# First layer norm of the third layer done inside the second layer's loop, with one group norm pass at its end

## The chip, the cores and the metric

The kernel runs on one core of one Trainium2 chip. The time is the device time of one launch in microseconds (us). Three runs of the kernel before took 1208.77, 1209.16 and 1212.43 us; the median is 1209.16. Five engines work side by side, each through its own list of instructions in order: TensorE (PE; its weight loads are shown as PEld), VectorE (DVE), ScalarE (ACT), GpSimd (POOL) and SyncE (SP), which here only issues DMAs. They wait for one another by semaphores.

## The reference, cut to what matters

The input is 16 images of 128 channels and 16x16 positions, float32. Four layers follow each other; the change lies where the second ends and the third begins:

```python
x = _L0_conv_ref(x, ...)                                # windowed attention
x = x + _L1_conv_ref(_gn(x), wq, bq, wk, bk, wv, bv, wo, bo)   # attention with 1x1 convolutions
t = _to_tokens(x)                                       # (16, 256, 128)
t = t + _L2_attn_ref(_ln_t(t), gn_scale, gn_bias, w_qkv, b_qkv, w_proj, b_proj)
t = t + _L2_ffn_ref(_ln_t(t), ...)                      # routed experts
...                                                     # a third attention and feed-forward layer

def _gn(v, G=32, eps=1e-05):      # group norm: 4 channels and all positions of an image
    g = v.reshape(B_, G, C_ // G, H_, W_)
    return ((g - mean) / jnp.sqrt(var + eps)).reshape(v.shape)

def _ln_t(v, eps=1e-05):          # layer norm over the 128 channels of a token
    return (v - mean) / jnp.sqrt(var + eps)
```

The third layer's attention (`_L2_attn_ref`) begins with a group norm of its own, with scale and bias, over the layer norm's result, so per image it needs the statistics of all 256 normalised tokens.

## The kernel before

All 16 images are kept on the chip. Channel form has the 128 channels on the partitions and 16 x 256 positions along them (`big0`, `big1`, 128x4096 each). Token form has 128 tokens on the partitions, in 32 tiles of 128 channels (`tt`, and `big0` seen as `a0`). The program is a chain of stages; each engine ends one with `stage_end`, a wait until TensorE, VectorE, ScalarE and GpSimd have all arrived. Each engine's list is written by hand.

A stage's loop is written with `staged`: each step is handed the image it begins (`cur`) and the images begun one, two, ... steps before (`prev`, `prev2`, ...), so that an image's work is spread over several steps; `lag` says how many. `staged` writes out the first groups of steps, makes a loop of the middle and writes out the last group and the drain, in which no new image begins. `first` is true only in what is written out.

The second layer's loop (`l1_step`, 16 steps, lag 2). VectorE's `l1_xg` normalises an image two steps ahead from group-norm means `gm` and factors `grs`. TensorE makes queries and keys (`l1_qk`), scores, values, four transposes of the probabilities, the weighted sum and the output projection. VectorE takes the row maximum straight from PSUM (line 1109), ScalarE the exponentials with their sums (773), VectorE the reciprocal (1112), GpSimd scales the probabilities (521), VectorE copies their transposes out (1121) and adds projection, bias and residual into `big1` (1126). ScalarE also copies queries, keys, values and weighted sums out of PSUM (761, 763, 786, 779).

Between this loop and the third layer's (`l2_step`, whose first scores are line 1748), one pass over everything:
- TensorE transposes all of `big1` to tokens (1670) and ScalarE copies them to `tt` (795).
- `layer_norm(0)`, in four groups of eight tiles: VectorE's statistics, aggregation and epsilon (1140, 1144, 1147), ScalarE's square root (803), VectorE's reciprocal and scaled negative mean (1151, 1153), ScalarE's normalisation into `a0` (808), TensorE's transposes back (1679), ScalarE's copy into `big1` (813). GpSimd adds the residual `tt` and the projection bias `rbias` onto `a0` in pieces of 128x1024 (535).
- `quarter_normed`: VectorE's image statistics (1021). After eight images a group norm of those (1069, TensorE 1601 and 1605, the square root on ScalarE 752), then scale and bias (1176 to 1178) and the first two images' `l2_h` (1165). The second eight images' group norm comes after the last transposes.
- TensorE's queries, keys and values of the first image (1704, 1705, 1710), ScalarE's copies (844, 845, 851), and GpSimd's mask of the queries (559).

## Time and profile before

| | us |
|---|---|
| median of 3 runs | 1209.16 |
| profiled execution | 1201.74 |
| its span, first to last instruction | 1199.6 |
| PE busy | 861.1 (72%) |
| DVE busy | 743.9 (62%) |
| ACT busy | 634.6 (53%) |
| POOL busy | 524.1 (44%) |

The mean granted TensorE clock was 0.878 of 2.4 GHz. The rows further down come from this one execution, with times counted from the span's start. A row in order of time has start and duration, engine, line, operation, what it writes and reads, its shape and how many instructions were merged into it; in brackets the idle time of that engine just before and what ended it. An engine's busy time doesn't say that it was the bound: all of them wait for one another, so for a stretch one looks for the wait that ends last. Most of the buffers shown as `arena` are stage-local parts of one memory.

### The profile page before, as it was taken

What the parts mean: (1) busy time and instruction counts of PE and PEld (TensorE: products, weight loads), DVE (VectorE), ACT (ScalarE), POOL (GpSimd) and SP (SyncE); (2) the same over time, 40 slices, a digit from 0 to 9 for tenths busy, and PEclk for the clock granted to TensorE, in tenths of its full rate; (3) what the DMA queues carried; (4) which work ended last, traced back from release to release, by engine and by line L of the source; (5) the groups of instructions that cost most, each with busy time, mean ns of one, the idle gap of its engine ahead of it and who ended that gap; (6) DMA issues with size and microseconds to landing.
All of it is one profiled execution on the core that took longest, in us unless ns stands there. A gap on an engine that the chain in (4) does not pass through costs nothing. (4 is left out here: it accounts for less than half of the span.)

```text
span 1199.6 us, 22865 instructions
## 1 busy us (share of the span) xinstructions
PE 861.1 (72%) x7406; PEld 668.7 (56%) x7406; DVE 743.9 (62%) x1661; ACT 634.6 (53%) x1938; POOL 524.1 (44%) x542
## 2 busy tenths in 40 slices
PE   4787877984999898894005561689999999997107
PEld 2555656863666666663003451578788778785106
DVE  6999974657477777775940002656666757564666
ACT  4899975555687777772003111755545555562201
POOL 5788861216122222221016884565555555652010
PEclk9999998995799999996557776799999999998558
DMA  8600000000000000003102336100000000000202
GB/s 271 159 0 0 0 2 1 0 1 1 1 2 1 0 0 0 0 1 104 36 25 58 53 46 130 31 1 1 1 1 0 0 0 0 0 2 13 59 4 73
DMA packets 44510, 32.29 MB, mean 27 GB/s; under 512 B 3102, under 2 KB 41278, under 8 KB 44454
## 3 DMA queue, kind: packets, MB, share of 16 engines
q1 hardware_dynamic: 38567, 27.13, 8.0%
q0 software_dynamic: 5888, 4.46, 2.8%
q8 instruction: 30, 0.49, 0.2%
q14 instruction: 25, 0.20, 0.1%
HBM read 18.57 MB, written 12.88 MB: 26 GB/s over the span
## 5 line engine op out<-in xcount | busy, mean ns | idle before, releaser
L954 ACT ACTIVATE arena<-ps,arena 128x256 f32<-128x256 f32 x256 | 117.7, 472 | 28.6 <-DVE arena L1433 14.4
L876 ACT ACTIVATE arena<-ps,arena 128x256 f32<-128x256 f32 x256 | 117.9, 477 | 23.4 <-DVE arena L1246 22.4
L1920 PEld LDWEIGHTS ps<-arena 128*128 128x128 f32 x1024 | 120.7, 192 | 14.7 <-issue 11.5
L1920 PE MATMUL ps<-arena 128*128 128x128 f32 x1024 | 127.9, 278 | 0.3 <-POOL arena L646 0.3
L544 POOL TENSOR_TENSOR rrs<-rve,work 128x1 f32<-128x1 f32 x64 | 35.3, 552 | 202.8 <-DVE rve L1200 202.8
L1895 PE MATMUL ps<-arena,wdn 128*128 128x256 f32 x512 | 121.2, 380 | 1.2 <-ACT arena L954 1.2
L1895 PEld LDWEIGHTS ps<-arena,wdn 128*128 128x128 f32 x512 | 93.6, 190 | 12.1 <-issue 1.4
L1433 DVE TENSOR_REDUCE arena<-ps 128x4 f32<-128x1024 f32 x64 | 77.7, 1214 | 16.3 <-PE ps L1895 16.3
L945 ACT ACTIVATE wdn<-ps 128x512 f32<-128x512 f32 x64 | 38.2, 597 | 90.9 <-PE ps L1920 90.7
L1246 DVE TENSOR_REDUCE arena<-ps 128x4 f32<-128x1024 f32 x64 | 77.6, 1212 | 5.2 <-PE ps L1748 5.2
L646 POOL TENSOR_TENSOR arena<-wpost,arena 128x512 f32<-128x512 f32 x64 | 66.5, 1039 | 26.0 <-DVE arena L1425 26.0
L1748 PE MATMUL ps<-arena 32*128 32x256 f32 x512 | 75.1, 414 | 2.1 <-issue 1.4
L502 POOL TENSOR_TENSOR arena<-arena 128x1024 f32<-128x1024 f32 x32 | 61.1, 1909 | 34.9 <-DVE arena L1042 34.7
L1768 PE MATMUL ps<-const,arena 128*128 128x128 f32 x512 | 75.6, 283 | 0.6 <-DVE arena L1255 0.3
L636 POOL TENSOR_TENSOR wdn<-arena,wpre 128x512 f32<-128x512 f32 x64 | 67.4, 1054 | 1.3
L1768 PEld LDWEIGHTS ps<-const,arena 128*128 128x128 f32 x512 | 59.1, 148 | 14.7 <-ACT arena L876 7.9
L1442 DVE COPY wdn<-ps 128x512 f32<-128x512 f32 x64 | 43.9, 686 | 31.7 <-PE ps L1920 30.8
L508 POOL TENSOR_TENSOR arena<-arena 128x1024 f32<-128x1024 f32 x32 | 61.2, 1913 | 1.2 <-DVE arena L1053 1.2
L1374 DVE TENSOR_TENSOR arena<-ps,gat 128x512 f32<-128x512 f32 x8 | 5.5, 691 | 90.4 <-PE ps L1844 67.4
L551 POOL TENSOR_TENSOR big<-ra,const 128x128 f32 (+1 forms) x64 | 29.1, 455 | 72.2 <-DVE ra L1211 72.2
L613 POOL DMA_INDIRECT sums_d<-arena,idx x32 | 50.2, 1570 | 13.3 <-issue 8.8
L905 ACT ACTIVATE arena<-ps 128x512 f32<-128x512 f32 x8 | 4.7, 593 | 96.3 <-PE ps L1824 96.3
(293 smaller groups left out, 2221.5 us busy)
## 6 DMA issues: line engine op xcount, KB each, us to landing
rows_d<-big SPq DMA_DIRECT2D x2, 2048.0 KB, 8.7
big<-sums_d SPq DMA_DIRECT2D x8, 512.0 KB, 7.3
big<-in_x SPq DMA_DIRECT2D x4, 512.0 KB, 8.3
sums_d<-wdn SPq DMA_DIRECT2D x1, 2048.0 KB, 10.7
sums_d<-tt SPq DMA_DIRECT2D x1, 2048.0 KB, 15.5
out<-wdn SPq DMA_DIRECT2D x8, 256.0 KB, 2.1
arena<-in_wup SPq DMA_DIRECT2D x8, 170.5 KB, 2.4
wdn<-in_wdn SPq DMA_DIRECT2D x1, 1360.0 KB
```

What stands on the lines that cost most here:

```text
L502: pool.tensor_tensor(x, x, mx0[:, u, :].unsqueeze(2).broadcast_to([P, 16, 64]), ALU.subtract).then_inc(l0["shift"], 1)
L508: pool.tensor_tensor(x, x, sm0[:, s1 % 2, 1, :].unsqueeze(2).broadcast_to([P, 16, 64]), ALU.mult).then_inc(l0["norm"], 1)
L636: pool.tensor_tensor(qx3[:, u, t, :, :], x.unsqueeze(2).broadcast_to([P, 4, H2, QB]), wpre[:, :].unsqueeze(1).unsqueeze(3).broadcast_to([P ...
L646: pool.tensor_tensor(mix3[:, u, :, :], wpost[:, :].unsqueeze(1).broadcast_to([P, 4, P]), rc3[:, u, :].unsqueeze(2).broadcast_to([P, 4, P]) ...
L876: act.activation(p2[:, u, h, :], ps[:, 2 * u + h // 2, (h % 2) * HW:(h % 2 + 1) * HW], ACT.Exp, bias=mx2[:, u, h:h + 1], accum_out=sm2[:, ...
L954: act.activation(p3[:, u, h, :], ps[:, 2 * u + h // 2, (h % 2) * HW:(h % 2 + 1) * HW], ACT.Exp, bias=mx3[:, u, h:h + 1], accum_out=sm3[:, ...
L1246: dve.tensor_reduce(mx2[:, u, :], ps[:, 2 * u:2 * u + 2, :].rearrange("p a (h k) -> p (a h) k", k=HW), AX.X, ALU.max, negate=True).then_in ...
L1433: dve.tensor_reduce(mx3[:, u, :], ps[:, 2 * u:2 * u + 2, :].rearrange("p a (h k) -> p (a h) k", k=HW), AX.X, ALU.max, negate=True).then_in ...
L1748: ins = pe.matmul(ps[:, 2 * u + g, v * HW:(v + 1) * HW], qm2[rows, bu, v, qt * P:qt * P + P], k2[rows, bu, :], start=True, stop=True)
L1768: pe.transpose(ps[:, 4 + h // 2, ((h % 2) * 2 + kt) * P:((h % 2) * 2 + kt + 1) * P], p2[:, pc % 2, h, kt * P:kt * P + P], ident).then_inc( ...
L1895: ins = pe.matmul(ps[:, 2 * u + t // 2, (t % 2) * HW:(t % 2 + 1) * HW], qx3[:, bu, 4 * c4 + t, :, :].rearrange("p h q -> p (h q)"), qk3[:, ...
L1920: pe.matmul(ps[:, 4 + kt, t * P:(t + 1) * P], p3[:, pc % 2, t, kt * P:kt * P + P], mix3[:, pc % 2, t, :], start=True, stop=True).then_inc( ...
```

## The change

The layer norm ahead of the third layer is moved into the second layer's loop, whose lag becomes 5 (4 on GpSimd). `LN_END` shifts the semaphore counts of the later layer norm. With i the image a step begins:
- Image i-2: VectorE writes the residual sum into a small buffer `x1s` in place of `big1`.
- Image i-3: TensorE transposes it to tokens, ScalarE copies them to `xr1`, VectorE takes statistics, aggregation and epsilon, GpSimd raises to the power -0.5 (in place of the square root and the reciprocal), VectorE makes the scaled negative mean.
- Image i-4: ScalarE normalises into `an1`; GpSimd adds `xr1` and then `rbias`, into `a0`.
- Image i-5: TensorE transposes `an1` back, ScalarE copies it into `big1`, VectorE takes the image statistics.

After the loop one group norm covers all 16 images, and its square root too is a power on GpSimd. The bias matmul and its addition to `rbias` move ahead of the second layer's first images. GpSimd's mask of the queries and the third layer's loop have no edit, but for waits that no longer apply.

ScalarE's list in one step of the loop's body, before (773 the exponentials, 779 the weighted sum, 761 and 763 queries and keys, 786 values):

```order
L771 REGISTER_ALU
L773 ACTIVATE arena<-ps,arena 128x256 x2
L777 ISA
L779 ACTIVATE arena<-ps,vecs 128x256
L758 REGISTER_ALU
L761 ACTIVATE arena<-ps,work 128x256
L763 ACTIVATE arena<-ps,vecs 128x256
L786 ACTIVATE arena<-ps 128x256
```

The same step now (791 the normalisation, 800 the copy to `xr1`, 808 the exponentials, 813 the copy into `big1`, 818, 778, 780 and 825 as 779, 761, 763 and 786 before):

```order
L791 ACTIVATE arena<-arena 128x128 x2
L800 ACTIVATE arena<-ps 128x256
L808 ACTIVATE arena<-ps,arena 128x256 x2
L813 ACTIVATE big<-ps 128x256
L818 ACTIVATE arena<-ps,vecs 128x256
L778 ACTIVATE arena<-ps,work 128x256
L780 ACTIVATE arena<-ps,vecs 128x256
L825 ACTIVATE arena<-ps 128x256
```

Three instructions now stand ahead of the exponentials and one behind them.

GpSimd's list from the end of the second layer's loop body on, before (521 the probabilities, 528 a memset, 535 the additions, 559 the query mask):

```order
L118 REGISTER_ALU
L118 COMPARE_AND_BRANCH
L521 TENSOR_TENSOR arena<-arena 128x512 x2
L528 MEMSET arena 128x1536
L535 TENSOR_TENSOR big<-big,tt 128x1024
L535 TENSOR_TENSOR big<-big,rbias 128x1024
```

And now, one step of the loop (536 the power, 540 the probabilities, 546 and 549 the additions):

```order
L536 TENSOR_TENSOR arena<-arena,work 128x2
L539 REGISTER_ALU
L540 TENSOR_TENSOR arena<-arena 128x512
L546 ISA
L546 TENSOR_TENSOR big<-arena 128x256
L547 ISA
L549 TENSOR_TENSOR big<-big,rbias 128x256
```

Where GpSimd had one instruction a step and eight additions of 128x1024 behind the loop, a step now holds four, with the probabilities between the power of one image and the additions of another.

The diff, without the parts that only rename or renumber, and without TensorE's and VectorE's code that was taken out between the loops:

```diff
...
-GN_STATS = (B, B + 4 + B // 2, B + 4 + B // 2 + 4 + B // 2)
+GN_STATS = (B, B + 4 + 2 * B)
...
-            def l1_step(cur):
-                k, u = cur
-                pool.wait_ge(l1["rc"], 2 * k + u + 1)
-                pool.tensor_tensor(p1[:, u, :, :], p1[:, u, :, :], rc1[:, u, :].unsqueeze(2).broadcast_to([P, 2, HW]),
-                                   ALU.mult).then_inc(l1["norm"], 1)
-            staged(pool, B // 2, 2, 0, l1_step)
+            a0 = big0[:, :].rearrange("p (t c) -> p t c", c=C)
+            def l1_step(*at):
+                cur, prev3, prev4 = at[0], at[3], at[4]
+                if prev3 is not None:
+                    i3, u3 = 2 * prev3[0] + prev3[1], prev3[1]
+                    pool.wait_ge(ln["ve"], i3 + 1)
+                    pool.tensor_tensor(lrs1[:, u3, :], lve1[:, u3, :], minus_half.broadcast_to([P, 2]), ALU.pow).then_inc(ln["r"], 1)
+                if cur is not None:
+                    k, u = cur
+                    pool.wait_ge(l1["rc"], 2 * k + u + 1)
+                    pool.tensor_tensor(p1[:, u, :, :], p1[:, u, :, :], rc1[:, u, :].unsqueeze(2).broadcast_to([P, 2, HW]),
+                                       ALU.mult).then_inc(l1["norm"], 1)
+                if prev4 is not None:
+                    i4, u4 = 2 * prev4[0] + prev4[1], prev4[1]
+                    dst = a0[:, bass.ds(2 * i4, 2), :]
+                    pool.wait_ge(ln["a"], i4 + 1)
+                    pool.tensor_tensor(dst, an1[:, u4, :, :], xr1[:, u4, :, :], ALU.add).then_inc(ln["ta"], 1)
+                    pool.wait_ge(ln["ta"], 3 * i4 + 1)
+                    pool.sem_inc(ln["ta"], 1)
+                    pool.tensor_tensor(dst, dst, rbias[:, 0, :].unsqueeze(1).broadcast_to([P, 2, C]), ALU.add).then_inc(ln["ta"], 1)
+            pool.wait_ge(setup, 12)
+            staged(pool, B // 2, 2, 4, l1_step)
             stage_end(pool, 2)
             pool.memset(vp2[:, :, :, :, :], 0.0).then_inc(setup_pool, 1)
-            a0 = big0[:, :].rearrange("p (t c) -> p t c", c=C)
-            for g in range(4):
-                t = slice(8 * g, 8 * g + 8)
-                pool.wait_ge(ln["a"], g + 1)
-                pool.wait_ge(ln["aT"], 8 * (g + 1))
-                for i, x in enumerate((tt[:, t, :], rbias[:, 0, :].unsqueeze(1).broadcast_to([P, 8, C]))):
-                    pool.tensor_tensor(a0[:, t, :], a0[:, t, :], x, ALU.add).then_inc(ln["ta"], 1)
-                    if i == 0:
-                        pool.wait_ge(ln["ta"], 2 * g + 1)
+            pool.wait_ge(l1["sum"], 8)
+            pool.tensor_tensor(grs, gsum[:, 5, :], minus_half.broadcast_to([P, B]), ALU.pow).then_inc(l1["sqrt"], 1)
...
-            def l1_step(cur, prev, prev2):
+            def l1_step(*at):
+                cur, prev2, prev3, prev4, prev5 = at[0], at[2], at[3], at[4], at[5]
+                if prev4 is not None:
+                    i4, u4 = 2 * prev4[0] + prev4[1], prev4[1]
+                    act.wait_ge(ln["rs"], i4 + 1)
+                    if prev5 is not None:
+                        act.wait_ge(ln["aT"], i4 - 1)
+                        act.wait_ge(ln["ta"], 3 * i4 - 3)
+                    for t in range(2):
+                        ins = act.activation(an1[:, u4, t, :], xr1[:, u4, t, :], ACT.Identity, bias=lnm1[:, u4, t:t + 1],
+                                             scale=lrs1[:, u4, t:t + 1])
+                    ins.then_inc(ln["a"], 1)
+                if prev3 is not None:
+                    i3, u3 = 2 * prev3[0] + prev3[1], prev3[1]
+                    act.wait_ge(ln["tr"], i3 + 1)
+                    if prev5 is not None:
+                        act.wait_ge(ln["ta"], 3 * i3 - 3)
+                        act.wait_ge(ln["ve"], i3 - 1)
+                    act.activation(xr1[:, u3, :, :].rearrange("p t c -> p (t c)"), ps[:, 6, 0:HW], ACT.Copy).then_inc(ln["t"], 1)
...
+                if prev5 is not None:
+                    i5 = 2 * prev5[0] + prev5[1]
+                    act.wait_ge(ln["aT"], i5 + 1)
+                    act.activation(big1[:, bass.ds(i5 * HW, HW)], ps[:, 7, 0:HW], ACT.Copy).then_inc(ln["aTs"], 1)
...
-            staged(act, B // 2, 2, 2, l1_step)
+            staged(act, B // 2, 2, 5, l1_step)
...
-                link(dve.reciprocal(grs[:, x], gsum[:, 4, x]))
-            group_norm(0, slice(0, B))
+                if n == 0:
+                    link(dve.reciprocal(grs[:, x], gsum[:, 4, x]))
...
+            group_norm(0)
+            dve.wait_ge(late_loads, 32)
+            dve.wait_ge(ln["gpe"], 1)
+            link(dve.tensor_tensor(rbias[:, 0, :], ps[:, 7, 0:C], rbias[:, 0, :], ALU.add))
...
+                if prev3 is not None:
+                    i3, u3 = 2 * prev3[0] + prev3[1], prev3[1]
+                    dve.wait_ge(ln["t"], i3 + 1)
+                    dve.sem_inc(ln["st"], 1)
+                    for t in range(2):
+                        ins = dve.bn_stats(lst1[:, u3, t, :], xr1[:, u3, t, :])
+                    ins.then_inc(ln["st"], 1)
+                    dve.wait_ge(ln["st"], 3 * i3 + 2)
+                    dve.sem_inc(ln["st"], 1)
+                    for t in range(2):
+                        ins = dve.bn_aggr(lmv1[:, u3, t, :], lst1[:, u3, t, :])
+                    ins.then_inc(ln["mv"], 1)
+                    dve.wait_ge(ln["mv"], i3 + 1)
+                    dve.tensor_scalar(lve1[:, u3, :], lmv1[:, u3, :, 1], EPS, None, ALU.add).then_inc(ln["ve"], 1)
+                if cur is not None:
...
-                    x = big1[:, bass.ds(i2 * HW, HW)]
-                    dve.scalar_tensor_tensor(x, ps[:, 5, 0:HW], vec("bo1"), x, ALU.add, ALU.add).then_inc(l1["x1"], 1)
+                    if prev4 is not None:
+                        dve.wait_ge(ln["tr"], i2 - 1)
+                    dve.scalar_tensor_tensor(x1s[:, prev2[1], :], ps[:, 5, 0:HW], vec("bo1"), big1[:, bass.ds(i2 * HW, HW)],
+                                             ALU.add, ALU.add).then_inc(l1["x1"], 1)
+                if prev3 is not None:
+                    dve.wait_ge(ln["r"], i3 + 1)
+                    if prev5 is not None:
+                        dve.wait_ge(ln["a"], i3 - 1)
+                    dve.scalar_tensor_tensor(lnm1[:, u3, :], lmv1[:, u3, :, 0], -1.0, lrs1[:, u3, :], ALU.mult,
+                                             ALU.mult).then_inc(ln["rs"], 1)
+                if prev5 is not None:
+                    i5 = 2 * prev5[0] + prev5[1]
+                    dve.wait_ge(ln["aTs"], i5 + 1)
+                    dve.sem_inc(l1["st"], 1)
+                    image_stats(i5)
...
+            group_norm(1)
+            link(dve.tensor_scalar(gsc, grs, vec("gns"), None, ALU.mult))
+            link(dve.tensor_tensor(gbi, gm, gsc, ALU.mult))
+            link(dve.tensor_scalar(gbi, gbi, -1.0, vec("gnb"), ALU.mult, ALU.add))
+            l2_h(0, 0)
+            l2_h(1, 1)
...
+            pe.matmul(ps[:, 7, 0:C], vec("bv2").broadcast_to([P, P]), mat("p2"), start=True, stop=True).then_inc(ln["gpe"], 1)
+            group_norm(0)
...
+                if prev3 is not None:
+                    i3 = 2 * prev3[0] + prev3[1]
+                    pe.wait_ge(l1["x1"], i3 + 1)
+                    if prev4 is not None:
+                        pe.wait_ge(ln["t"], i3)
+                    for t in range(2):
+                        ins = pe.transpose(ps[:, 6, t * P:t * P + P], x1s[:, prev3[1], t * P:t * P + P], ident)
+                    ins.then_inc(ln["tr"], 1)
...
+                if prev5 is not None:
+                    i5 = 2 * prev5[0] + prev5[1]
+                    pe.wait_ge(ln["a"], i5 + 1)
+                    if not first(i5, 1):
+                        pe.wait_ge(ln["aTs"], i5)
+                    for t in range(2):
+                        ins = pe.transpose(ps[:, 7, t * P:t * P + P], an1[:, prev5[1], t, :], ident)
+                    ins.then_inc(ln["aT"], 1)
...
```

## Rows read from the trace of the kernel before

**Rows 1.** Busy time by stretch: us, then busy us (instructions) PE, PEld, DVE, ACT, POOL; PEclk, DMA

```profile
200.00:240.00 40.00, 39.10 (x207) 32.25 (x205) 26.15 (x48) 22.65 (x76) 10.39 (x10) 1.00 0.00 0
...
261.20:301.20 40.00, 18.34 (x92) 14.93 (x92) 27.63 (x115) 24.17 (x58) 21.10 (x10) 0.67 0.00 1
...
301.20:310.00 8.80, 8.80 (x35) 6.11 (x36) 3.46 (x7) 5.49 (x19) 1.04 (x1) 0.50 0.00 0
```

**Rows 2.** One loop step, in order of time: start us, us, engine, line, operation [idle <-releaser]

```profile
227.96 0.69 DVE L1109 TENSOR_REDUCE arena<-ps 128x2 f32<-128x512 f32 x1
...
228.68 0.47 ACT L773 ACTIVATE arena<-ps,arena 128x256 f32<-128x256 f32 x1 [1.85 <-DVE arena L1109]
...
229.82 0.60 PE L1653 MATMUL ps<-const,arena 128*128 128x128 f32 x4
...
229.98 1.04 POOL L521 TENSOR_TENSOR arena<-arena 128x512 f32<-128x512 f32 x1 [3.20 <-DVE arena L1112]
...
230.28 0.89 DVE L1099 TENSOR_SCALAR arena<-big,gsum 128x256 f32 x1 [0.38 <-PE ps L1644]
...
230.67 0.40 ACT L786 ACTIVATE arena<-ps 128x256 f32<-128x256 f32 x1
...
230.93 1.13 PE L1627 MATMUL ps<-arena 128*128 128x256 f32 x4
...
232.20 0.69 DVE L1109 TENSOR_REDUCE arena<-ps 128x2 f32<-128x512 f32 x1
```

**Rows 3.** End of the second layer's loop, in order of time

```profile
253.28 0.69 DVE L1109 TENSOR_REDUCE arena<-ps 128x2 f32<-128x512 f32 x1 [0.46 <-PE ps L1627]
...
260.66 0.48 DVE L1126 SCALAR_TENSOR_TENSOR big<-ps,vecs,big 128x256 f32<-128x256 f32 x1 [1.86 <-PE ps L1658]
```

**Rows 4.** Between the two loops, in order of time

```profile
261.88 0.29 DVE L1162 TENSOR_TENSOR rbias<-ps,rbias 128x128 f32<-128x128 f32 x1 [0.73 <-PE ps L1666]
...
263.46 1.64 DVE L1140 BATCH_NORM_STATS2 lst<-tt 128x6 f32<-128x128 f32 x8 [1.29 <-ACT tt L795]
...
265.14 0.64 DVE L1144 BATCH_NORM_AGGREGATE lmv<-lst 128x2 f32<-128x6 f32 x8
...
269.38 3.18 ACT L808 ACTIVATE big<-tt,lnm,lrs 128x128 f32<-128x128 f32 x8 [0.37 <-DVE lnm L1153]
...
277.17 2.34 POOL L535 TENSOR_TENSOR big<-big,rbias 128x1024 f32<-128x1024 f32 x1
...
278.28 1.26 DVE L1153 SCALAR_TENSOR_TENSOR lnm<-lmv,lrs 128x8 f32<-128x8 f32 x1
```

**Rows 5.** Groups by line: xcount | busy us, mean ns | idle us before <-releaser

```profile
L544 POOL TENSOR_TENSOR rrs<-rve,work 128x1 f32<-128x1 f32 x64 | 35.3, 552 | 202.8 <-DVE rve L1200 202.8
...
L629 POOL TENSOR_TENSOR arena<-arena 128x512 f32<-128x512 f32 x16 | 20.3, 1267 | 0.6 <-DVE arena L1403 0.6
...
L535 POOL TENSOR_TENSOR big<-big,tt 128x1024 f32<-128x1024 f32 x4 | 9.4, 2355 | 16.6 <-PE ps L1679 16.6
...
L1198 DVE BATCH_NORM_AGGREGATE rmv<-rst 128x2 f32<-128x6 f32 x64 | 11.6, 182 | 9.4 <-DVEq L1197 4.4
```

**Rows 6.** The first group norm and the loop's start, in order of time

```profile
179.44 0.43 DVE L1021 BATCH_NORM_STATS2 bst<-big 128x6 f32<-128x256 f32 x1 [0.56 <-ACT big L741]
...
180.01 0.59 PE L1601 MATMUL ps<-bst,const 128*128 128x16 f32 x4 [1.46 <-DVEq L386]
...
182.62 0.17 DVE L1090 TENSOR_SCALAR gsum<-ps 128x16 f32<-128x16 f32 x1 [0.79 <-PE ps L1605]
...
184.77 0.73 DVE L1099 TENSOR_SCALAR arena<-big,gsum 128x256 f32<-128x256 f32 x2
...
187.34 0.47 ACT L761 ACTIVATE arena<-ps,work 128x256 f32<-128x256 f32 x1 [2.90 <-PE ps L1617]
```

**Rows 7.** Start of the third layer, in order of time

```profile
301.17 2.08 PE L1748 MATMUL ps<-arena 32*128 32x256 f32 x8 [0.44 <-issue]
...
307.01 1.04 POOL L559 TENSOR_TENSOR arena<-arena,const 128x512 f32<-128x512 f32 x1 [7.77 <-ACT arena L844]
```

More of the change, by code:

```diff
@@ L233, in build @@
         oT1 = take([P, HW])
+        x1s = take([P, 2, HW])
+        xr1 = take([P, 2, 2, C])
+        an1 = take([P, 2, 2, C])
+        lst1 = take([P, 2, 2, 6])
+        lmv1 = take([P, 2, 2, 2])
+        lve1 = take([P, 2, 2])
+        lrs1 = take([P, 2, 2])
+        lnm1 = take([P, 2, 2])
         l1 = {n: sem("l1_" + n) for n in (
@@ L1658, in l1_step, with layer_norm @@
                     pe.matmul(ps[:, 5, 0:HW], mat("o1"), oT1[:, :], start=True, stop=True).then_inc(l1["proj"], 1)
+            pe.wait_ge(setup, 12)
             l1_qk(0, 0)
-            staged(pe, B // 2, 2, 2, l1_step)
+            staged(pe, B // 2, 2, 5, l1_step)
             stage_end(pe, 2)
-            pe.matmul(ps[:, 5, 0:C], vec("bv2").broadcast_to([P, P]), mat("p2"), start=True, stop=True).then_inc(ln["gpe"], 1)
-            for t in range(NT):
-                if t % 4 == 0 and t >= 8:
-                    pe.wait_ge(ln["t"], t // 4 - 1)
-                pe.transpose(ps[:, (t // 4) % 2, (t % 4) * P:(t % 4 + 1) * P], big1[:, t * P:(t + 1) * P], ident).then_inc(ln["tr"], 1)
             a0 = big0[:, :].rearrange("p (t c) -> p t c", c=C)
-            def layer_norm(call, quarter):
+            def layer_norm(quarter):
                 for t in range(NT):
-                    pe.wait_ge(ln["a"], 4 * call + t // 8 + 1)
+                    pe.wait_ge(ln["a"], LN_END["a"] + t // 8 + 1)
                     if t % 4 == 0 and t >= 8:
-                        pe.wait_ge(ln["aTs"], 8 * call + t // 4 - 1)
+                        pe.wait_ge(ln["aTs"], LN_END["aTs"] + t // 4 - 1)
                     pe.transpose(ps[:, 2 + (t // 4) % 2, (t % 4) * P:(t % 4 + 1) * P], a0[:, t, :], ident).then_inc(ln["aT"], 1)
```

91 lines of the change are left out of this document (32 added, 59 removed).

## The prediction

> **What bounds the kernel now.** I first read the busy shares by stretch, then the instructions in order of time around the change, then the groups by line for prices. The kernel is a chain of stages with a barrier between them, and the change touches two of them: the second layer's loop, and the 40 us between that loop and the third layer's loop. In that gap no engine is the bound: TensorE works 18.3 of 40 us, VectorE 27.6, ScalarE 24.2, GpSimd 21.1, and the granted clock is 0.67 [rows 1]. It is one layer norm over all 32 token tiles and two group norms, each engine waiting for the one before. The gap runs from the end of the loop's last VectorE instruction (260.66 + 0.48 = 261.14, [rows 3]) to the first score matmul of the third layer at 301.17 [rows 7]: 40.0 us that a better arrangement could remove.
>
> The second layer's loop has one image per step. A step lasts 4.24 us, read from one row maximum (VectorE, line 1109) to the next, 227.96 to 232.20 [rows 2]. What repeats is a circle: maximum 0.69, exponentials on ScalarE from 228.68, then without a gap three biased copies and the value copy to 231.07, and the next scores at 230.93 [rows 2]. ScalarE's idle stretch is only the one before the exponential, 1.85 us [rows 2].
>
> **What is removed.** The 40.0 us between the loops, whole.
>
> **What each step gains.** From step 5 on, up to step 15, a step holds all the new work: TensorE four transposes, ScalarE a copy out, two normalisations and a copy back, VectorE two statistics, two aggregations, an epsilon add, a scaled mean and image statistics, GpSimd a power and two additions of 128x256. None of the engines is overfilled by that: eight normalisations took 3.18 [rows 4], so two are 0.8, which with the copy of 0.40 [rows 2] fits the idle 1.85. TensorE shows 39.1 busy of 40 us inside the loop [rows 1], with ends that are modelled; if all of it is real, four transposes (0.60, [rows 2]) make a step 4.15 + 0.60 = 4.75. What matters is the new circle, since the copy out (line 800) waits until GpSimd has done both additions of the image two before, one step earlier, as the buffer is reused. Following it round:
> - ScalarE's copy of 128x256, 0.40 [rows 2], and 0.05 to wake.
> - VectorE: two of the eight statistics in 1.64 and two of the eight aggregations in 0.64 [rows 4], with a little filling 0.47 and 0.22; the epsilon add 0.17 [rows 6]; ahead of the aggregation the loops with counted waits show 9.4 us of idle time in 64, 0.15 each [rows 5]; starts 0.08. Together 1.09.
> - GpSimd's power: 0.55 for 128x1 [rows 5]. 128x2 isn't in the trace; it lies between 0.55 (the width costs nothing) and 1.10 (all of it is per column). I take 0.55, the row it is nearest to, and 0.07 to wake: 0.62.
> - The probabilities' scaling on GpSimd, 1.04 [rows 2].
> - Two additions: 1.27 at 128x512 and 2.36 at 128x1024 [rows 5] are 2.1 ns an element, so 128x256 is 0.72; two with their starts 1.56.
> - Two VectorE instructions that get in between GpSimd's: the next image's normalisation (line 1133) about 0.25 and the scaled mean (line 1183) about 0.15. ScalarE wakes 0.05.
>
> The sum is 0.45 + 1.09 + 0.62 + 1.04 + 1.56 + 0.40 + 0.05 = 5.2 us a step, against 4.24. The old circle with its one added copy, some 0.30 since consecutive copies overlap, comes to 4.54, so of these three bounds it is the new circle that ends last.
>
> The insertions of 0.25 and 0.15 are my reading of the lock between VectorE and GpSimd. The scaled mean at 278.28 took 1.26 while GpSimd added from 277.17 to 279.51; it ended at 279.54, at the boundary to GpSimd's next addition [rows 4]. The normalisation at 230.28 took 0.89 beside GpSimd's 1.04 [rows 2], where two with GpSimd idle took 0.73 [rows 6]. So VectorE waits for the running GpSimd instruction, and gets in ahead of the next.
>
> The Trainium skill ("SBUF — State Buffer", section "SBUF: two separate sides") says that VectorE and GpSimd share one pair of ports as an exclusive lock, held for a whole instruction, with the loser fully blocked. By that rule the change, which gives GpSimd three more instructions a step, works against VectorE, and the trace's 1.26 agrees with it. A waiting VectorE instruction that loses at every boundary would make it the second rival below.
>
> **The loop's sum.** From step 5 to step 15 there are ten periods: 10 x (5.2 - 4.24) = 9.6. Steps 3 and 4 hold part of the work, 0.8 together. At the start the bias matmul and its addition now stand ahead of the first images: the addition took 0.29 behind that matmul, with 0.73 of idle time ahead of it [rows 4]; I take 0.6 for both, at most 1.0, at least 0.3.
>
> **The drain.** The lag goes from two steps to five. Before, from the last maximum (253.28) to the end took 7.9 [rows 3]. After: step 15 without the next image's normalisation, to the end of its additions, 5.35; two steps without the probabilities' scaling, 5.2 - 1.04 - 0.25 = 3.9 each; then the last image alone: copy, statistics and power 2.16, an addition of the image before it and the scaled mean 0.92, two normalisations 0.97 (3.18 for eight, [rows 4], and a start), transposes 0.5, copy 0.45, image statistics 0.47 (one took 0.43, [rows 6]): 5.5. Together 18.6, so 10.8 more.
>
> **From the loop to the third layer.** One group norm over 16 images now stands here. The one ahead of the second layer had the same form: from the last statistics (179.87) over the first matmul at 180.01 to the epsilon add's end at 182.79 it took 2.9 [rows 6]. Then GpSimd's power on 128x16. Its bounds are 0.55 (one column's price, [rows 5]) and 8.8 (sixteen times that); I take 0.6, the 128x1 row with fifteen more elements at 2.1 ns. Then three small instructions of about 0.2 each with their waits, like the epsilon add's 0.17 [rows 6], 0.7; two images scaled and the query and key matmuls at the low clock, 184.77 to 187.34 for the same pair, 2.57 [rows 6]; the query's copy 0.47 [rows 6]; GpSimd's mask 1.04 [rows 7], which stays where it was; starts 0.4. Together 8.7 to the first scores. The memset of the value buffer lies beside the group norm. The third layer's first stretch ran at a granted clock of 0.50, 1.2 GHz, before [rows 1]; TensorE is as idle ahead of it after the change, so I count no gain there. The table load for the exponential that went away was hidden behind the first maximum.
>
> **Sum.** 0.6 + 0.8 + 9.6 + 10.8 + 8.7 = 30.5 us stand where 40.0 stood: 9.5 us less. The profiled execution took 1201.74 (span 1199.6), so it would be 1192.2. The runs' median, 1209.16, lies 7.4 higher; the same difference gives 1199.7.
>
> **Rivals.**
> - *The old circle stays the bound (faster).* If two additions of 128x256 cost less than the line says, the counted waits hide, and TensorE's busy time is not all real, the new circle falls under 4.54. Then ten periods give 0.66 less each and the drain about 1: 17 us gained, 1192. For it: ScalarE's idle 1.85 takes the new work whole. Against it: the sum must shrink by 0.66.
> - *VectorE loses the lock (no change to tell).* If the next image's normalisation misses the end of the power and waits for the scaling, and the scaled mean for both additions, the normalisations on ScalarE and so the copy come later, and a step is 5.9. Ten periods more by 0.7: 2.5 gained, 1206.7. For it: the margin at the power's end is under 0.2 us, and 0.89 beside 0.36 shows that the scaling blocks it [rows 2, 6]. Against it: 279.54 shows that VectorE gets in. At 6.15 the whole gap would only have been moved into the loop.
> - *The power costs by the column (slower).* At 0.55 a column, the 14 steps with a power pay 0.55 more each (7.7), and the 128x16 power 8.2 more: 15.9 against 9.5, so 6.4 slower, 1215.6. With a price c for each further column the gain is gone from c = 9.5 / 29 = 0.33 on, and it is slower by more than 3.6 from 0.45. Against it: part of the 0.55 is the start of any GpSimd instruction; the two additions' line leaves 0.18 at no width, so c is below 0.37.
>
> **Chances and range.** Forecast 0.50, old circle 0.19, lock lost 0.19, power by the column 0.07, something not seen 0.05, most of it slower. A measurement of this kernel tells about 0.3%, 3.6 us, from no change. The forecast is faster than that in nine of ten of its cases (a step up to 5.8), the old circle in all, the lock in a third: faster 0.74; the rest of these and a third of the power's cases are the same, 0.15; slower 0.11. The likeliest case alone spans 1194 to 1205 (a step from 4.7 to 5.7); with the others 1188.5 to 1209.5.
>
> **What would show it.** The distance between row maxima in the loop's middle: 5.2 (4.54 and 5.9 are the rivals). GpSimd full from the power to the second addition, and ScalarE's copy out starting as the additions end. Normalisation of the next image near 0.5 beside the power, not 0.9 beside the scaling. The power at 0.55 for two columns, below 1 for sixteen. The loop's end near 283 and the first score of the third layer near 292. The forecast is wrong if a step is above 6, or if the third layer's loop itself takes a different time than before.

## The result, and the profile after

The changed kernel takes 1206.0 us (median of eleven runs, 1203.5 to 1208.6), the kernel before 1209.9 (eleven runs, 1203.9 to 1213.5). The ratio is 0.9967, 95% interval 0.9952 to 0.9981: 2.3 to 5.8 us faster. The forecast was 9.5 us.

The table is worked out from the starts of VectorE's rows in each trace. "Changed part" runs from the end of the first layer's last statistics to the third layer's first row maximum. The second column is a second profile of the kernel before (experiment `before_again`).

| us | before | before, again | after |
|---|---|---|---|
| last statistics to second layer's first maximum | 10.48 | 10.91 | 11.49 |
| its first to its last maximum | 62.93 | 62.91 | 72.27 |
| its last maximum to the third layer's first | 50.10 | 50.11 | 34.97 |
| changed part, sum | 123.51 | 123.93 | 118.73 |
| third layer, first to last maximum | 235.23 | 239.77 | 240.62 |
| span | 1199.6 | 1207.4 | 1203.8 |

The part that was changed is 4.8 to 5.2 us shorter, which lies within the interval of the times. The third layer's loop, which the change does not touch, differs by 4.5 us between two profiles of the same kernel, and the start by 0.4.

The changed kernel by stretch (us; busy us and instructions of PE, PEld, DVE, ACT, POOL; granted clock; DMA share; GB/s): start, loop, drain, from the loop to the third layer's scores, and one stretch of the third layer:

```profile
181.70:193.20 11.50, 6.01 (x19) 4.57 (x20) 2.50 (x13) 3.62 (x5) 0.00 (x0) 0.58 0.00 1
193.20:265.50 72.30, 69.09 (x360) 54.81 (x360) 49.50 (x154) 51.64 (x164) 38.58 (x48) 0.97 0.00 1
265.50:286.00 20.50, 9.69 (x50) 6.31 (x48) 11.21 (x37) 9.51 (x28) 11.84 (x17) 0.83 0.00 1
286.00:298.30 12.30, 5.30 (x18) 3.99 (x18) 2.57 (x13) 0.84 (x2) 5.32 (x3) 0.50 0.00 0
...
370.00:390.00 20.00, 18.79 (x110) 12.64 (x108) 10.63 (x26) 11.34 (x42) 3.81 (x7) 0.66 0.00 1
```

Against [rows 1]: TensorE is shown busy in 69.1 of the loop's 72.3 us (its ends are modelled; the next rows show it waiting), GpSimd in 38.6. From the last maximum to the third layer's scores 47.9 us stood before, 7.9 of drain and 40.0 between the loops; 20.5 and 12.3 are left, 32.8. TensorE and GpSimd are about half busy in them, as they were in the 40.0; VectorE (13.8) and ScalarE (10.4) are idler than they were.

One middle step in order of time (answers to [rows 2]); the copy out is line 800, the power 536, the scaling 540, the two additions 546 and 549, the next image's normalisation 1133, the scaled mean 1183:

```profile
226.01 0.39 ACT L800 ACTIVATE arena<-ps 128x256 f32<-128x256 f32 x1 [0.73 <-POOL big L549]
...
226.54 0.49 DVE L1151 BATCH_NORM_STATS2 arena<-arena 128x6 f32<-128x128 f32 x2 [0.89 <-ACT arena L800]
...
227.45 0.17 DVE L1159 TENSOR_SCALAR arena<-arena 128x2 f32<-128x2 f32 x1
...
227.70 0.70 POOL L536 TENSOR_TENSOR arena<-arena,work 128x2 f32<-128x2 f32 x1 [1.80 <-DVE arena L1159]
...
227.87 0.41 DVE L1133 TENSOR_SCALAR arena<-big,gsum 128x256 f32 x1
...
228.38 1.04 POOL L540 TENSOR_TENSOR arena<-arena 128x512 f32<-128x512 f32 x1
...
229.25 0.19 DVE L1183 SCALAR_TENSOR_TENSOR arena<-arena 128x2 f32<-128x2 f32 x1
...
229.38 0.72 POOL L546 TENSOR_TENSOR big<-arena 128x256 f32 x1
...
230.29 0.72 POOL L549 TENSOR_TENSOR big<-big,rbias 128x256 f32 x1 [0.19 <-POOLq L548]
...
231.05 0.38 ACT L800 ACTIVATE arena<-ps 128x256 f32<-128x256 f32 x1 [0.54 <-POOL big L549]
```

The circle of the prediction can be read down the rows: the copy is released by the second addition (230.29 + 0.72 = 231.01), GpSimd works from 227.70 to there with one pause of 0.19, and the step is 231.05 - 226.01 = 5.04; steps of 5.04 and 5.12 take turns. Each of the ten copies from 220.89 to 266.67 starts 0.03 to 0.12 us after the end of a second addition. From the loop's last maximum to the third layer's scores (answers to [rows 3, 7]):

```profile
265.49 0.69 DVE L1144 TENSOR_REDUCE arena<-ps 128x2 f32<-128x512 f32 x1
...
271.75 0.38 ACT L800 ACTIVATE arena<-ps 128x256 f32<-128x256 f32 x1 [0.74 <-issue]
...
275.84 0.38 ACT L800 ACTIVATE arena<-ps 128x256 f32<-128x256 f32 x1
...
279.92 0.38 ACT L800 ACTIVATE arena<-ps 128x256 f32<-128x256 f32 x1
...
285.56 0.43 DVE L1050 BATCH_NORM_STATS2 bst<-big 128x6 f32<-128x256 f32 x1 [0.80 <-ACT big L813]
```

```profile
286.14 1.00 PE L1649 MATMUL ps<-bst,const 128*128 128x16 f32 x4 [1.14 <-DVEq L397]
...
288.43 1.03 PE L1653 MATMUL ps<-bst,const 128*128 128x16 f32 x4 [1.29 <-DVE bst L1117]
289.58 0.17 DVE L1120 TENSOR_SCALAR gsum<-ps 128x16 f32<-128x16 f32 x1 [1.21 <-PE ps L1653]
289.90 2.90 POOL L558 TENSOR_TENSOR gsum<-gsum,work 128x16 f32<-128x16 f32 x1 [2.42 <-DVEq L1121]
292.83 0.23 DVE L1228 TENSOR_SCALAR gsum<-gsum,vecs 128x16 f32<-128x16 f32 x1 [3.07 <-POOL gsum L558]
...
296.77 1.04 POOL L580 TENSOR_TENSOR arena<-arena,const 128x512 f32<-128x512 f32 x1 [3.97 <-ACT arena L874]
...
298.26 2.08 PE L1807 MATMUL ps<-arena 32*128 32x256 f32 x8
```

The reader is to see 20.5 us of drain and 12.3 us from its end (285.99) to the scores, in which one GpSimd instruction of 2.90 us stands alone.

### The profile page after: what moved, and what is told of

Its sections match the earlier page's. It is cut to its first block and busy times, and to the rows that moved or that the text cites. A ratio compares the mean times of both kernels' runs of the same rounds, so it can differ in the third digit from the quotient of the medians.

```text
span 1203.8 us, 23090 instructions
## 1 busy us (share of the span) xinstructions
PE 867.1 (72%) x7398; PEld 669.5 (56%) x7398; DVE 737.2 (61%) x1668; ACT 634.0 (53%) x1946; POOL 542.3 (45%) x583
## 5 line engine op out<-in xcount | busy, mean ns | idle before, releaser
L667 POOL TENSOR_TENSOR arena<-wpost,arena 128x512 f32<-128x512 f32 x64 | 66.5, 1039 | 26.4 <-DVE arena L1472 26.4
L1807 PEld LDWEIGHTS ps<-arena 32*128 32x128 f32 x512 | 46.9, 197 | 18.1 <-ACT arena L906 5.8
```

What stands on the lines that cost most here:

```text
L667: pool.tensor_tensor(mix3[:, u, :, :], wpost[:, :].unsqueeze(1).broadcast_to([P, 4, P]), rc3[:, u, :].unsqueeze(2).broadcast_to([P, 4, P]) ...
L1807: ins = pe.matmul(ps[:, 2 * u + g, v * HW:(v + 1) * HW], qm2[rows, bu, v, qt * P:qt * P + P], k2[rows, bu, :], start=True, stop=True)
```

## The experiments

All stages in us from the starts of rows as above, in one profile each; "ratio" is to the kernel before, timed anew beside each group of runs (medians 1208.4 to 1208.9; for the changed kernel 1209.9).

| | start | loop | to third layer | changed part | third layer's loop | median | ratio, interval |
|---|---|---|---|---|---|---|---|
| changed kernel | 11.49 | 72.27 | 34.97 | 118.73 | 240.62 | 1206.0 | 0.9967, 0.9952-0.9981 |
| before_again | 10.91 | 62.91 | 50.11 | 123.93 | 239.77 | 1208.5 | 0.9982, 0.9961-1.0003 |
| sqrt_scalar | 11.18 | 71.55 | 32.41 | 115.14 | 242.14 | 1197.9 | 0.9888, 0.9847-0.9929 |
| four_buffers | 11.49 | 71.24 | 33.47 | 116.20 | 234.74 | 1197.3 | 0.9891, 0.9853-0.9928 |
| kept_warm | 11.50 | 72.25 | 37.76 | 121.51 | 238.26 | 1206.2 | 0.9967, 0.9941-0.9993 |
| values_early | 11.72 | 72.65 | 34.40 | 118.77 | 236.11 | 1204.7 | 0.9968, 0.9947-0.9988 |
| four_values_early | 11.49 | 72.68 | 33.22 | 117.39 | 242.44 | 1199.7 | 0.9926, 0.9896-0.9955 |
| all_three | 12.08 | 72.08 | 29.92 | 114.08 | 240.64 | 1201.0 | 0.9930, 0.9903-0.9958 |
| four_ordered | 11.15 | 66.49 | 33.49 | 111.13 | 239.37 | 1198.7 | 0.9927, 0.9899-0.9955 |
| ordered_all | 11.49 | 70.03 | 29.73 | 111.25 | 236.09 | 1190.7 | 0.9862, 0.9833-0.9890 |
| ordered_no_swap | 11.49 | 67.00 | 29.66 | 108.15 | 234.38 | 1190.8 | 0.9873, 0.9841-0.9904 |

**before_again.** No edit.

> The kernel before, unchanged, profiled a second time. The first profile of it took 1201.74 us, 8.2 us less than the median of its eleven runs (1209.89); in it the third layer's loop ran 235.2 us from its first to its last row maximum (303.38 to 538.6) at full granted clock after 330 us. The profile of the changed kernel, taken at its own median, shows 240.6 us there, with a stretch of low clock from 375 to 388. Theory: that stretch is nothing that the change brings, the first profile was a lucky execution without it; this run is then near 1209 and shows such a stretch, or some other 6 to 8 us that the first profile lacks, in the third layer's loop or in the parts that the change leaves alone. Rival: the change brings it (other timing ahead of the loop); then this profile has no such stretch, the third layer's loop takes 235 again, and whatever its time is, it is lost elsewhere.

This profile's span is 1207.4. A stretch of the third layer's loop, first in this profile, then in the first profile of the kernel before:

```profile
370.00:395.00 25.00, 23.68 (x154) 16.29 (x155) 13.48 (x31) 14.27 (x54) 4.28 (x8) 0.73 0.01 2
```

```profile
370.00:390.00 20.00, 18.54 (x161) 12.73 (x162) 13.58 (x32) 15.04 (x58) 4.28 (x8) 1.00 0.01 2
```

The low-clock stretch of the changed kernel (0.66 from 370 to 390) stands in the old kernel too. Counted from maximum to maximum, this profile loses 6.0 us against the first one over the stretch, and the changed kernel's profile 5.7; the loop as a whole differs by less (239.77 against 235.23), since the first profile lost 1.6 in a short low stretch from 320 to 330, which this one lacks. The theory held; the change does not bring it. The first profile lay so far under its median partly because it lacked the long stretch.

**sqrt_scalar.**

```diff
-pool.tensor_tensor(grs, gsum[:, 5, :], minus_half..., ALU.pow)
+act.activation(lrs[:, 0:1], vec("v1"), ACT.Sqrt)          # early: brings the table
+act.activation(gsum[:, 4, :], gsum[:, 5, :], ACT.Sqrt)    # then dve.reciprocal(grs, gsum[:, 4])
```

> The second group norm's inverse root as a square root on ScalarE and a reciprocal on VectorE, as the first group norm does it, with an earlier throwaway square root so that the table load (1.28 us at 185.42) lies beside the statistics. In the changed kernel GpSimd's power on 128x16 stands alone on the path, 2.90 us from 289.90; the prediction had 0.6. Theory: the root and reciprocal take 0.21 + 0.25 and two wakes, about 0.6, so the first score of the third layer comes 2.3 us earlier after the loop's end (10.0 instead of 12.3), and the time falls by about 2 us, to 1204. Rival: the exponential's table has to be loaded again, 1.28 us ahead of the first exponential, and if that isn't hidden behind the first maximum only 1 us is left.

The root and what follows, and the two table loads:

```profile
283.42 1.28 ACT L912 ACT_TABLE_LOAD   x1
...
287.48 0.17 DVE L1121 TENSOR_SCALAR gsum<-ps 128x16 f32<-128x16 f32 x1 [1.20 <-PE ps L1653]
287.74 0.22 ACT L914 ACTIVATE gsum<-gsum 128x16 f32<-128x16 f32 x1 [2.83 <-DVEq L1122]
...
288.28 0.23 DVE L1228 TENSOR_SCALAR gsum<-gsum,vecs 128x16 f32<-128x16 f32 x1
...
294.22 1.28 ACT L904 ACT_TABLE_LOAD   x1
...
297.10 0.47 ACT L904 ACTIVATE arena<-ps,arena 128x256 f32<-128x256 f32 x1 [1.60 <-DVE arena L1295]
```

From the epsilon add's end to the scale takes 0.63 instead of 3.08, so 2.45 come back, as the theory had it; the second table load ends 1.6 us before the exponential that needs it, so the rival falls. The median fell by 8 us, more than this path explains: three of its six runs lie at 1193.1 to 1193.9 with a mean granted clock of 0.880 to 0.881, three at 1201.8 to 1204.1 with 0.868 to 0.873. The difference between these two groups is not the root's, and what places a run in one of them is not settled.

**four_buffers.**

```diff
-xr1 = take([P, 2, 2, C])          # and an1; the loop written out four times
+xr1 = take([P, 4, 2, C])
-    act.wait_ge(ln["ta"], 3 * i3 - 3)
+    act.wait_ge(ln["ta"], 3 * i3 - 9)
```

> Four buffers instead of two for the copied tokens and the normalised ones, so the copy out on ScalarE waits for GpSimd's additions of the image four before, which are long done; the loop is unrolled four times for it. Theory (the circle through the reused buffer sets the step, 5.08 us): without it the step falls to the next bound, 4.5 (exponentials and copies on ScalarE) to 4.75 (TensorE), ten periods gain 3 to 6 us and the drain one or two: 1199 to 1202. Rival: GpSimd and VectorE taking turns on their lock, or TensorE, set the step themselves; it stays at 5.0 or above and the time at 1205 to 1206.

Neither: the mean step stayed at 5.04, but steps of 4.42 and 5.65 alternate. A long and a short one (scaling line 541, normalisation of the next image 1134):

```profile
238.76 0.69 DVE L1145 TENSOR_REDUCE arena<-ps 128x2 f32<-128x512 f32 x1
...
240.79 0.70 POOL L536 TENSOR_TENSOR arena<-arena,work 128x2 f32<-128x2 f32 x1 [0.90 <-DVE arena L1160]
...
241.37 1.27 DVE L1134 TENSOR_SCALAR arena<-big,gsum 128x256 f32<-128x256 f32 x1 [0.60 <-PE ps L1712]
241.47 1.03 POOL L541 TENSOR_TENSOR arena<-arena 128x512 f32<-128x512 f32 x1
...
244.43 0.67 DVE L1145 TENSOR_REDUCE arena<-ps 128x2 f32<-128x512 f32 x1
...
246.56 0.42 DVE L1134 TENSOR_SCALAR arena<-big,gsum 128x256 f32<-128x256 f32 x1
246.65 0.70 POOL L536 TENSOR_TENSOR arena<-arena,work 128x2 f32<-128x2 f32 x1 [2.50 <-DVE arena L1160]
...
248.85 0.69 DVE L1145 TENSOR_REDUCE arena<-ps 128x2 f32<-128x512 f32 x1
```

In the long step the normalisation came at the power's end and had to wait out the scaling: 1.27 instead of 0.42, and VectorE's copies behind it are late by as much. The scaled mean too waited for both additions (243.56, 0.61). That is the prediction's second rival (5.9), in every other step, uncovered when the reused buffer was out of the way. The short step is not its first rival (4.54): TensorE's next query matmuls start at 238.78, 243.97 and 248.87, 5.19 and 4.90 apart, so the short distance between maxima is in part a late maximum made up for.

**kept_warm.** Extra matmuls, whose results nobody reads, where TensorE is idle from the drain to the third layer.

```diff
+for _ in range(n):   # 6 per drain step, 4 and 9 in the group norm, 4 ahead of the scores
+    pe.matmul(ps[:, 2, 0:HW], ident, mats[:, 0:2, :]...)
```

> The changed kernel with extra 128x128 by 256 matmuls into an unused bank, results unused, where TensorE is idle in the drain, in the second group norm and ahead of the third layer's first scores. In the changed kernel the granted clock is 0.50 from 285 to 309; eight scores take 2.08 us there against 1.13 at full clock. The prediction counted no gain or loss from the clock. Theory: the low clock costs about 0.4 us in each of the two averaging matmul pairs, 1 us up to the first scores and some 4 us in the first stretch of the third layer; held at 1.0 the time falls by 4 to 6 us, to 1200 to 1202. Rival: the third layer's first stretch waits for maxima and exponentials, not for TensorE, or the clock falls later instead: less than 2 us.

```profile
289.47 0.59 PE L1649 MATMUL ps<-bst,const 128*128 128x16 f32 x4 [0.24 <-PEq L397]
...
291.72 0.52 PE L1655 MATMUL ps<-bst,const 128*128 128x16 f32 x4
...
301.30 1.13 PE L1816 MATMUL ps<-arena 32*128 32x256 f32 x8
```

```profile
265.00:300.00 35.00, 30.06 (x153) 24.83 (x152) 13.18 (x50) 10.52 (x30) 16.98 (x19) 1.00 0.00 1
...
460.00:480.00 20.00, 18.83 (x110) 12.93 (x104) 11.19 (x26) 10.79 (x39) 3.37 (x6) 0.66 0.00 0
```

The clock held at 1.00 through the gap, and the theory's prices ahead of the first maximum show: the averaging pairs took 0.59 and 0.52 where they had taken 1.00 and 1.03, eight scores 1.13 where they had taken 2.08. But the extra matmuls stood in the way (the drain took 22.8 instead of 20.5, and the first pair began 1.8 us after the last statistics instead of 0.15), so the way to the first maximum became 2.8 us longer. The third layer's first maxima then came 3.3 us apart against 3.9 and 3.3: behind the first maximum the low clock costs 0.6, not the theory's 4. The low stretch in the loop came all the same, at 460 to 480. The theory's 4 to 6 us did not come; what a held clock would give if it cost nothing was not measured.

**values_early.** TensorE's two value matmuls moved ahead of the transposes of the normalised tokens.

> The changed kernel (two buffers) with TensorE's value matmuls of an image moved ahead of the transposes of the normalised tokens and the attention output, so that VectorE's normalisation of the next image (which waits for them) can start up to 1 us earlier, well before GpSimd's scaling. In the changed kernel's middle steps that normalisation is not blocked (0.41 beside the power) and every step is 5.08. Theory (the circle through the reused buffer sets the step of the changed kernel): nothing changes, step 5.0 to 5.1, and 0 to 1 us in the time from the first layer's end to the third layer's first maximum (118.7 us before). Rival (turn-taking on the lock sets it): the step falls, to 4.7 or below.

Step 5.11, changed part 118.77 against 118.73, as the theory said. The run decides less than it seems to: VectorE's normalisation still starts 0.16 after the power and takes 0.41 beside it, so the race was not moved, and in each middle step ScalarE now waits 0.37 to 0.39 for the attention output (line 1710), which is another bound (next run). That the circle sets the step of the changed kernel rests on its rows: the copies follow the second additions, and no normalisation of the middle steps is held up (0.40 or 0.41).

**four_values_early.** Both edits.

> Four buffers as in four_buffers, and the value matmuls early as in values_early. With four buffers alone steps of 4.42 and 5.65 alternated: in the long one the next image's normalisation started 0.1 us ahead of GpSimd's scaling, took 1.27 instead of 0.42 and ended with it. Theory: the reused buffer and the lost lock are two bounds, each near 5.05; with both away all steps are 4.4 to 4.5, the loop of 71.2 us becomes 63 to 65, and first layer's end to third layer's first maximum falls from 116.2 to 108 to 110. Rival: with the one race avoided another instruction of VectorE loses the lock (the scaled mean against the additions), or TensorE is full; steps stay at 4.8 to 5.0.

All steps 5.04; the theory's number missed. No normalisation is held up any more (0.39 in each), but TensorE now reaches the attention output (line 1711) too late for ScalarE's copy of it (819):

```profile
235.58 0.61 PE L1695 MATMUL ps<-mats,arena 128*128 128x128 f32 x4
...
236.25 1.03 PE L1711 MATMUL ps<-arena 128*128 128x256 f32 x4
...
237.31 0.47 ACT L819 ACTIVATE arena<-ps,vecs 128x256 f32<-128x256 f32 x1 [0.48 <-PE ps L1711]
```

ScalarE's copies behind it (779, 781) hold the next scores, and so the next step. So the move put a third bound where the second had been.

**all_three.** four_values_early, the root of sqrt_scalar, and ScalarE's copy out (line 800 of the changed kernel) ahead of its normalisation (791).

> Four buffers and early value matmuls, the square root on ScalarE as in sqrt_scalar, and on ScalarE the copy out of an image put ahead of the normalisation of the image before it. In the drain a step takes 3.9 to 4.1 us because the copy stands behind the normalisation, which waits for the power and the scaled mean. Theory: the drain's four steps shorten by 0.5 to 0.9 each (2 to 4 us), the root gives 2.3 to 2.6 more; first layer's end to third layer's first maximum 102 to 106 us against 118.7 in the changed kernel and 123.5 in the kernel before, the time 1186 to 1192. Rival: the copy put first makes the exponentials or the normalisation late in the loop's middle and loses there what the drain gains; then 106 to 109.

The drain and gap fell to 29.92: 2.5 of that is the root, 0.8 the swap, less than expected; the loop stayed as in four_values_early. 114.1 lies beyond both ranges, and the median (1201.0) is no lower than four_values_early's (1199.7).

**four_ordered.** four_buffers with one wait more:

```diff
 pool.wait_ge(l1["rc"], i + 1)
+pool.wait_ge(l1["xg"], i + 3)     # VectorE has normalised image i + 2
 pool.tensor_tensor(p1..., ALU.mult)
```

> Four buffers as in four_buffers, and GpSimd's scaling of the probabilities waits until VectorE has normalised the next image, so that this instruction can't lose to it. In four_values_early the lock was not lost, but the value matmuls ahead of the attention output made TensorE late for ScalarE's copy (it waited 0.48 for that matmul in each step), and the step was 5.04; from start to start TensorE's matmuls of a step take 4.48 us. Theory: in four_buffers the long steps (5.65) are the lost lock and the short ones (4.42) TensorE full; with the order of the two fixed all steps are 4.4 to 4.6, the loop from first to last maximum 64 to 67 us instead of 71.2, and first layer's end to third layer's first maximum 109 to 112 instead of 116.2. Rival: VectorE and GpSimd trade places elsewhere (scaled mean behind the additions, copies behind the scaling) and the mean step stays at 4.9 to 5.1.

```profile
231.20 0.69 DVE L1147 TENSOR_REDUCE arena<-ps 128x2 f32<-128x512 f32 x1
...
233.29 0.70 POOL L536 TENSOR_TENSOR arena<-arena,work 128x2 f32<-128x2 f32 x1 [0.93 <-DVE arena L1162]
233.82 0.41 DVE L1136 TENSOR_SCALAR arena<-big,gsum 128x256 f32<-128x256 f32 x1 [0.43 <-PE ps L1714]
...
234.31 1.04 POOL L543 TENSOR_TENSOR arena<-arena 128x512 f32<-128x512 f32 x1 [0.31 <-DVE arena L1136]
...
235.79 0.69 DVE L1147 TENSOR_REDUCE arena<-ps 128x2 f32<-128x512 f32 x1
```

GpSimd gives away 0.31 and every middle step is 4.59; the loop falls from 71.2 to 66.5. The theory held for the stages: the lock race was worth 0.45 a step. The copy out now starts at 231.63, as the second addition begins and not as it ends. The median did not fall with it (1198.7 against 1197.3); this profile has the low-clock stretch in the third layer's loop (239.37), that of four_buffers has not (234.74). Two buffers with this wait alone were not run; in the changed kernel's rows the wait is already met, since the normalisation ends at 228.28 and the scaling starts at 228.38.

**ordered_all** and **ordered_no_swap.** four_ordered, the root on ScalarE, and GpSimd's first addition waiting for the scaled mean (`pool.wait_ge(ln["rs"], i3 + 1)`); the first also with the swap on ScalarE.

> As four_ordered, with GpSimd's first addition also waiting for VectorE's scaled mean (which took 0.57 to 0.68 behind that addition in the drain, 0.15 free), the square root on ScalarE, and the copy out ahead of the normalisation. Theory: against four_ordered the root gives 2.5, the scaled mean 0.4 to 0.5 in each of five steps of the drain, the copy's place 0.7 in all (33.2 less 2.6 to 29.9 in all_three): first layer's end to third layer's first maximum 103 to 107, the time 1188 to 1195. Rival: the addition's wait makes GpSimd late in the loop's middle and the step rises to 4.8 or more: 108 to 112.

> As ordered_all, with ScalarE's copy out behind the normalisation, as in the changed kernel. Theory: 0.5 to 1.5 us longer in the drain than ordered_all, the loop the same. Rival: the copy ahead of the normalisation costs in the loop (it makes the normalised tokens and so TensorE's transposes later), and this order is the shorter one.

The swap costs in the loop (step 4.87 against 4.59), since the exponentials (line 811) now stand behind a normalisation (801) that stands behind that copy (793); the maximum they need was ready at 232.73:

```profile
232.04 0.69 DVE L1149 TENSOR_REDUCE arena<-ps 128x2 f32<-128x512 f32 x1 [0.27 <-PE ps L1682]
...
232.26 0.39 ACT L793 ACTIVATE arena<-ps 128x256 f32<-128x256 f32 x1 [1.16 <-PE ps L1691]
...
232.63 0.88 ACT L801 ACTIVATE arena<-arena 128x128 f32<-128x128 f32 x2
...
233.42 0.46 ACT L811 ACTIVATE arena<-ps,arena 128x256 f32<-128x256 f32 x1
```

The number of ordered_all's rival came (4.87), but not by its reason: GpSimd's added wait stands in both runs, and without the swap the step is 4.59. The rival of ordered_no_swap held on the loop. The drain and gap are the same with the swap and without (29.73, 29.66), so the theory's 0.5 to 1.5 us are not there either. Without the swap the changed part is 108.15 us, 10.6 less than in the changed kernel; root and ordered scaled mean together took 3.8 from drain and gap. The medians of the two runs are the same (1190.7 and 1190.8), so the swap's 3.1 us in the changed part do not show in the time. At 1190.8 us ordered_no_swap is faster than the changed kernel by 15 us and than the kernel before by 18. Of the 17.0 between its span (1186.8) and the changed kernel's, 10.6 lie in the changed part and 6.2 in the third layer's loop, whose low-clock stretch its profile lacks.

## Why the prediction was wrong, by its own steps

| term, us | predicted | in the profile |
|---|---|---|
| start of the loop, more than before | 0.6 | 1.0 |
| first to last maximum, more than before | 10.4 | 9.3 |
| last maximum to loop's end | 18.6 | 20.5 |
| loop's end to the first scores | 8.7 | 12.3 |
| change in all | -9.5 | -4.8 |

- **The circle was right as a mechanism.** The circle over the reused buffer, its release by the second addition and the place of the drain are in the rows. The prices around it were not.
- **The power's price was the step that failed most.** The prediction took 0.6 for 128x16; it is 2.90. The three widths now known, 0.55 (one column, [rows 5]), 0.70 (two) and 2.90 (sixteen), lie on a line of 0.157 a column. The prediction had a rival for that, priced at 0.55 a column; its bound "c is below 0.37" was right, but the forecast went by the lower end alone. Taking 0.6 was the fault where the other end was 8.8. That is 2.3 of the 4.7 missing, and sqrt_scalar, whose root and reciprocal take 0.63, gives 2.45 back.
- **The group norm's matmuls at the low clock** were priced at the first group norm's rows, which ran when TensorE had been busy (0.59, [rows 6]); here each pair took 1.00 and 1.03 after a drain that leaves TensorE idle. From statistics to epsilon it is 3.76 instead of 2.9: 0.85 missing. With the clock held (kept_warm) the pairs took 0.59 and 0.52, and the waits for them were 0.9 shorter together, so this is the clock's price. The forecast said that no gain came from the clock; it overlooked that a loss could. The other 0.4 of the gap's 3.6 lies in small terms.
- **The drain** was 1.9 longer. Its first term, 5.35 in the prediction with no working shown, took 6.18 (maximum at 265.49 to the second addition's end at 271.67), 1.18 of it before the copy out; a step is 4.09, not 3.9, because the power takes 0.70 and the scaled mean is held up behind the first addition (0.57 to 0.68); the last image took 6.15, not 5.5, above all because its transposes wait for the copy back of the image before and take 0.66 at the low clock, so that they end 1.0 behind the normalisation instead of 0.5. Ordering addition and scaled mean (ordered_no_swap) took 1.3 off beside the root's share.
- **The step of 5.2 came out 5.04 and 5.12 in turn, with terms off in both directions.** The power is 0.70 instead of 0.55; the two insertions of VectorE, 0.40 together, cost nothing, since the normalisation ran beside the power (0.41) and the scaled mean at the scaling's end, ahead of the first addition. The ten periods came to 8.4 instead of 9.6, steps 3 and 4 to 0.6 instead of 0.8; 0.6 of the 9.3 in the table is the loop's first step, whose scores took 1.77 at a clock still low where they had taken 1.13 before.
- **The next bound was not 4.54.** The prediction put the old circle at 4.54 and TensorE at 4.75, well below the new circle. Without the reused buffer the lost lock gave a mean of 5.04; avoiding that race by another order of TensorE's matmuls gave 5.04 again; only with buffers and the one wait was the step 4.59. TensorE's matmuls stand end to end there, so the 4.75 was 0.16 too much.
- **Near hits by luck.** The lock rival's time, 1206.7, is almost the measured 1206.0, but its mechanism is not in the changed kernel, where no normalisation of the middle steps is held up. The power rival's sum at the measured 0.157 a column gives 9.5 - 29 x 0.157 = 4.9, almost the trace's 4.8, but the loop, which was to pay 2.2 of that, came out shorter than forecast. And the chance of "faster" is 0.45 + 0.19 + 0.06 = 0.70 by the prediction's own parts, not 0.74.
- **"the third layer's loop itself takes a different time than before"** was named as what would make the forecast wrong. In the pair of profiles it did, by 5.4 us, but before_again shows that this is no effect of the change.
- **The start** was priced right: the bias matmul took 0.3 and its addition 0.3. The other 0.4 of the 1.0 is the second pair of averaging matmuls, 1.04 against 0.62 in the first profile of the kernel before; in before_again that pair took 1.04 too, and against it the start is 0.6 longer.

What stays open: what places the low-clock stretch in the third layer's loop. It stood at 375 to 395 in before_again and the changed kernel, 460 to 480 in sqrt_scalar, kept_warm, four_values_early and all_three, and 395 to 410 in four_ordered; the loop then took 238.3 to 242.4. The first profile of the kernel before, values_early, four_buffers and the two last versions have at most short ones, and it took 234.4 to 236.1. No run here moved the stretch on purpose. So times of these kernels can differ by some 6 us for that alone, and the causes above rest on the changed part of the traces, one profile for each kernel.

## What to carry to other kernels

When a serial passage is folded into a loop, price its lonely leftovers first (the drain, and each small instruction that now stands alone between two loops): here drain and gap gave back 5.5 of the 9.5 us expected. Before a wait is removed, list the bounds right behind it with their numbers; more buffers alone moved no mean step, more buffers with one ordering wait took 0.45 from each. When a profile lies far from the median of its runs, compare the stretches that the change touches, not the spans.

## What the runs showed of the hardware

- GpSimd's power grew with the columns: 0.55, 0.70 and 2.90 us for 128x1, 128x2 and 128x16. An addition of 128x256 took 0.72.
- A wait made a step shorter: with GpSimd's scaling held back 0.31 us the mean step fell from 5.04 to 4.59. The lost race cost 0.85 in one VectorE instruction (1.27 against 0.42). The Trainium skill ("SBUF — State Buffer", section "SBUF: two separate sides") says that when a VectorE instruction in a two-port mode, or with two inputs in SBUF, meets one of GpSimd, the one that starts first keeps the shared ports for its whole length and the other blocks. The blocking for the whole scaling agrees; but as the rows are drawn VectorE's instruction began 0.10 before the scaling and still waited for it, and beside a running power it was not held up at all (0.41), so here the measured rows decide which pairs collide.
- At a granted clock of 0.50 (1.2 GHz) eight scores took 2.08 us and a pair of averaging matmuls 1.00; at 1.00 (2.4 GHz, kept_warm) they took 1.13 and 0.59. Where VectorE waits for each of them, as in the group norm and up to the first maximum, that shows in full; behind the third layer's first maximum it showed as 0.6.
- Square root and exponential alternated on ScalarE with a table load of 1.28 us each, and in sqrt_scalar both loads lay in idle time between the loop and the third layer's first exponential.
